# Alternating the w matmuls of one edge group with the sum matmuls of an older group

### Which function is being tuned?

```python
h = jax.nn.silu(edge_scalars @ fcW1 * (1.0 / np.sqrt(RAD)))
w = h @ fcW2 * (1.0 / np.sqrt(HID))
wA, wB, wC, wD = (w[:, :64], w[:, 64:128], w[:, 128:160], w[:, 160:192])
xs = f_s[edge_src]
xv = f_v[edge_src]
...
outA = wA * xs * y0
outD = wD * jnp.einsum('eud,ed->eu', xv, y1) * INV3
outB = wB[:, :, None] * xs[:, :, None] * y1[:, None, :]
outC = wC[:, :, None] * xv * y0[:, :, None]
edge_feat = jnp.concatenate([outA, outD, outB.reshape(-1, MUL0 * 3), outC.reshape(-1, MUL1 * 3)], axis=1)
agg = jax.ops.segment_sum(edge_feat, edge_dst, num_segments=n)
```

### Which lines change?

In step i TensorE now does the first `w` matmul of group i-1, the sums of block 0 of group i-2, the second `w` matmul, block 2, the third, block 3, the fourth, block 4; then layer 0's second `h` matmul, and last the sums of block 1. The waits for the older group's products and for the window's release stand ahead of block 0, between the first and the second `w` matmul. The instructions are the same.

```diff
+                            def weigh(n, m):
+                                s1 = (s - 1) % 2
+                                return nc.tensor.matmul(w_ps[s1][:, m * (TG // HALVES) + n, 0:wn],
+                                                        h[last][s1][m * hid:(m + 1) * hid, n * P:(n + 1) * P],
+                                                        wo[m * hid:(m + 1) * hid, :])
+
+                            def windows(at, lo, width, kinds):
+                                s2 = (s - lag) % 2
+                                for t in range(TG):
+                                    ins = nc.tensor.matmul(at, prod[s2][:, t, lo:lo + width], hot[s2][:, t, kinds, :],
+                                                           start=t == 0, stop=t == TG - 1)
+                                return ins
+
+                            tiles = [(n, m) for n in range(TG // HALVES) for m in range(HALVES)]
+                            win, W = win_ps, EDGE_WIN
+                            sums = [(win[0:MID, 0:W], 0, MID, slice(0, 1)), (win[0:SC, W:(1 + XYZ) * W], PW, SC, slice(1, 1 + XYZ))]
+                            for c in range(XYZ):
+                                sums.append((win[SC:MID, (1 + c) * W:(2 + c) * W], PV + c * VC, VC, slice(0, 1)))
                             if live(i - 1, NG):
-                                s1 = (s - 1) % 2
                                 at_least(pe, active[last], i)
                                 at_least(pe, made, (i - 2) * K)
-                                for n in range(TG // HALVES):
-                                    for m in range(HALVES):
-                                        ins = nc.tensor.matmul(w_ps[s1][:, m * (TG // HALVES) + n, 0:wn],
-                                                               h[last][s1][m * hid:(m + 1) * hid, n * P:(n + 1) * P],
-                                                               wo[m * hid:(m + 1) * hid, :])
-                                ins.then_inc(weighed, 1)
+                                weigh(*tiles[0])
+                            if live(i - lag, NG):
+                                at_least(pe, made, (i - lag + 1) * K)
+                                at_least(pe, added, i - lag)
+                                windows(*sums[0])
+                            if live(i - 1, NG):
+                                weigh(*tiles[1])
+                            if live(i - lag, NG):
+                                windows(*sums[2])
+                            if live(i - 1, NG):
+                                weigh(*tiles[2])
+                            if live(i - lag, NG):
+                                windows(*sums[3])
+                            if live(i - 1, NG):
+                                weigh(*tiles[3]).then_inc(weighed, 1)
+                            if live(i - lag, NG):
+                                windows(*sums[4])
                             if w_mid and live(i, NG):
                                 at_least(pe, active[0], i + 1)
                                 nc.tensor.matmul(h_ps[0:HALVES * hid, 0:HC], wm[:, :], h[0][s % 2][:, :]).then_inc(hidden[1], 1)
                             if live(i - lag, NG):
-                                s2 = (s - lag) % 2
-                                at_least(pe, made, (i - lag + 1) * K)
-                                at_least(pe, added, i - lag)
-                                win, W, q, to = win_ps, EDGE_WIN, prod[s2], hot[s2]
...
-                                for at, lo, width, kinds in sums:
-                                    for t in range(TG):
-                                        ins = nc.tensor.matmul(at, q[:, t, lo:lo + width], to[:, t, kinds, :],
-                                                               start=t == 0, stop=t == TG - 1)
-                                ins.then_inc(summed, 1)
+                                windows(*sums[1]).then_inc(summed, 1)
                             own.pe(pe, i, s, r)
```

More of the change, by code:

```diff
@@ L911, in step @@
                             if live(i - lag, NG):
-                                s2 = (s - lag) % 2
-                                at_least(pe, made, (i - lag + 1) * K)
-                                at_least(pe, added, i - lag)
-                                win, W, q, to = win_ps, EDGE_WIN, prod[s2], hot[s2]
-                                sums = [(win[0:MID, 0:W], 0, MID, slice(0, 1)), (win[0:SC, W:(1 + XYZ) * W], PW, SC, slice(1, 1 + XYZ))]
-                                for c in range(XYZ):
-                                    sums.append((win[SC:MID, (1 + c) * W:(2 + c) * W], PV + c * VC, VC, slice(0, 1)))
-                                for at, lo, width, kinds in sums:
-                                    for t in range(TG):
-                                        ins = nc.tensor.matmul(at, q[:, t, lo:lo + width], to[:, t, kinds, :],
-                                                               start=t == 0, stop=t == TG - 1)
-                                ins.then_inc(summed, 1)
+                                windows(*sums[1]).then_inc(summed, 1)
                             own.pe(pe, i, s, r)
```

### What did one profiled run look like?

How to read it: one execution, slowest core, us unless ns; L and a number is a source line. 1 busy time by engine, 2 the same in 40 slices (tenths; PEclk the granted TensorE clock), 3 DMA queues, 4 the chain that set the end, 5 groups by cost and what they waited for, 6 DMA issues and landing times. The chain is left out here.

```text
span 9677.8 us, 183998 instructions
## 1 busy us (share of the span) xinstructions
PE 7866.5 (81%) x53213; PEld 6278.8 (65%) x53213; DVE 4798.7 (50%) x14528; ACT 3147.1 (33%) x8806; POOL 4559.8 (47%) x4226
## 2 busy tenths in 40 slices
PE   6777777767777778799999988999994888888888
PEld 4555555556666566577777777777773745766666
DVE  4433333334444444455655655555565874444444
ACT  2222222222222222344544545445450022222222
POOL 2444444435554544555665665566550004544444
PEclk9767676666666766566776777677677956777777
DMA  1111111111111111233333333333324601111111
GB/s 55 42 40 39 39 40 38 41 35 48 47 45 44 47 45 43 62 61 60 64 63 61 65 63 63 62 62 65 61 59 112 186 12 44 45 45 44 45 46 40
DMA packets 725316, 526.68 MB, mean 54 GB/s; under 512 B 239146, under 2 KB 672282, under 8 KB 724546
## 3 DMA queue, kind: packets, MB, share of 16 engines
q0 software_dynamic: 263424, 321.38, 15.7%
q1 hardware_dynamic: 461762, 203.68, 8.0%
HBM read 429.10 MB, written 95.52 MB: 54 GB/s over the span
## 5 line engine op out<-in xcount | busy, mean ns | idle before, releaser
L877 POOL DMA_INDIRECT l_edge_g<-node_table,l_edge_idx x2352 | 2339.6, 995 | 1823.8 <-issue 716.6
L921 PE MATMUL l_edge_win_ps<-l_edge_hot,l_edge_prod 128*32 128x40 f32 (+2 forms) x23520 | 2327.7, 268 | 824.5 <-issue 622.7
L921 PEld LDWEIGHTS l_edge_win_ps<-l_edge_hot,l_edge_prod 128*32 128x32 f32 (+2 forms) x23520 | 2094.3, 162 | 1159.7 <-issue 1069.2
L935 ACT ACTIVATE l_edge_h<-l_edge_h_ps 128x256 f32<-128x256 f32 (+1 forms) x784 | 341.1, 435 | 3895.6 <-PE l_edge_h_ps L897 1848.9
L1801 POOL DMA_INDIRECT att_g<-node_table,att_ends x784 | 1227.8, 1566 | 238.8 <-issue 238.8
L1794 POOL DMA_INDIRECT att_g<-node_table,att_ends x784 | 776.3, 990 | 1081.0 <-issue 1052.5
L751 DVE TENSOR_TENSOR sums_T<-sums_T,l_edge_win_ps 96x160 f32 x588 | 187.0, 318 | 2153.4 <-PE l_edge_win_ps L921 950.5
L1821 PE MATMUL att_turn<-ident,sums_T 128*128 128x128 f32 (+1 forms) x4704 | 981.8, 370 | 211.4 <-ACT att_score L1950 101.8
L1821 PEld LDWEIGHTS att_turn<-ident,sums_T 128*128 128x128 f32 (+1 forms) x4704 | 746.3, 187 | 411.0 <-issue 145.2
L904 PEld LDWEIGHTS l_edge_w_ps<-l_edge_wo,l_edge_h 64*128 64x128 f32 (+1 forms) x4704 | 648.3, 232 | 438.5 <-issue 419.6
L904 PE MATMUL l_edge_w_ps<-l_edge_wo,l_edge_h 64*128 64x192 f32 (+1 forms) x4704 | 886.6, 417 | 55.2 <-issue 53.9
(11 more groups left out here) (259 smaller groups left out, 12237.8 us busy)
## 6 DMA issues: line engine op xcount, KB each, us to landing
l_messages<-att_rows SPq DMA_DIRECT2D x196, 320.0 KB, 2.5
sum_msg<-l_messages SPq DMA_DIRECT2D x196, 320.0 KB, 3.5
l_edge_g<-node_table,l_edge_idx POOLq DMA_INDIRECT x2352
att_g<-node_table,att_ends POOLq DMA_INDIRECT x1568
att_ea<-in_edge_attr_T SPq DMA_DIRECT2D x196, 64.0 KB
l_scores<-att_score SPq DMA_DIRECT2D x784, 2.0 KB
node_table<-l_tail_rows SPq DMA_DIRECT2D x147, 80.0 KB
l_edge_idx<-in_src_groups SPq DMA_DIRECT2D x588, 2.0 KB
```

What stands on the lines that cost most here:

```text
L877: pool.indirect_dma_start(g[s][:, t, :], None, rows_of, bass.IndirectOffsetOnAxis(idx[s][:, t:t + 1], 0)).then_inc(fetched[s], 16)
L921: ins = nc.tensor.matmul(at, q[:, t, lo:lo + width], to[:, t, kinds, :], start=t == 0, stop=t == TG - 1)
```

### How long did it take before?

| what | value |
|---|---|
| time, median of 3 runs | 9636.75 us (9586.85 to 9657.0) |
| profiled execution | 9679.51 us, span 9677.8 us |
| TensorE matmul (PE) busy | 7866.5 us, 81% |
| TensorE weight load (PEld) busy | 6278.8 us, 65% |
| VectorE busy | 4798.7 us, 50% |
| ScalarE busy | 3147.1 us, 33% |
| GpSimd busy | 4559.8 us, 47% |
| mean granted TensorE clock | 0.715 |

### Faster or slower?

The edit cost 14.0% of the run time.

The changed kernel takes 10988.79 us (median of 10 runs, 10912.0 to 11025.12) against 9630.28 us, a ratio of 1.140 (95% interval 1.137 to 1.144): 14% slower. The profiled execution has a span of 10989.5 us and a mean granted clock of 0.616.

The account below looks back on a forecast made before the run. The prediction took TensorE's matmul chain to bound the edge passes. To 9637 us it added 134 us, half of a 267 us lost pairing with the rest returned, for about 9770 us, range 9500 to 10000 us.

Parts of the forecast that it names:

- a lost pairing of 267 us in layers 0 and 1: Edge passes, layers 0 and 1: w matmuls parted by sums no longer run side by side, 0.75 + 0.61 us times 196 groups.
- TensorE bounds the edge passes: Edge passes: TensorE's chain of matmuls hardly waits for data, so its time per group and how often it is held back count.
- layer 3 should hardly move: Layer 3's edge pass: w matmuls read 100 partitions and can't be paired, so parting them should cost hardly anything.
- half of the loss would come back through fewer gaps: Layers 0 and 1: thinner w work is held back less, shrinking gaps of 483 and 319 us; half of 267 us returns.
- the later end of `w` costs only slack: Edge passes: w ending later costs VectorE slack, not time, since most of its products run under the remaining sums.

### Why the direction was right and the size wrong

**The main cause.** TensorE sets the pace of the three edge passes, and splitting the four `w` matmuls makes each group longer on TensorE itself. In layer 1 at the slow clock (granted 0.50) four lone `w` matmuls, each between sums, take 3.74 us, where the undivided block took 1.58 us, and a group takes 10.12 us instead of 7.69 us. Over the three layers, 2.58 + 2.43 + 1.02 us more per group at the slow clock, times 196 groups, make 1182 us, an estimate beside the 1312 us that the profiled span grew (9677.8 to 10989.5 us). By layer it is rougher: 506, 476 and 200 us for layers 0, 1 and 3, which grew by 438, 583 and 305 us. With the four matmuls kept together, but the waits and the order of the sums as in the change, the kernel took 9627.93 us, 0.998 of the kernel before.

**Two parts of the cost, told apart.** The first is the lost pairing in layers 0 and 1. Two `w` matmuls that read different halves of the partitions, placed together between sums, took 0.94 us, as long as one alone (0.93 us); two of the same half took 1.57 us. With two pairs of different halves the kernel took 9812.56 us, with two pairs of the same half 10260.17 us: 447 us for the pairing alone. The Trainium skill states this in "TensorE: Matmul & The Clock Gate", section "Why this matters for your kernels": matmuls of few rows run concurrently when each lies in a row group of its own. The trace agrees, with 0.94 us against 1.57 us.

The second part is paid for each return, or visit, to `w`. A second `w` matmul of the same half adds 1.57 - 0.94 = 0.63 us, while a lone one takes 0.93 us: a visit costs some 0.30 us by itself. Four lone matmuls are three visits more than one block and lose two pairings, so by this estimate `w` grows by 3 x 0.30 + 2 x 0.63 = 2.16 us per group, and 3.74 - 1.58 = 2.16 us is what layer 1 shows. The sums, cut up as well, add 5.23 - 4.96 = 0.27 us. In layer 3, where nothing pairs, a `w` matmul takes 0.68 us in the block of four and 0.80 to 0.94 us alone, 0.88 us more for the four, and the layer went from 1621 to 1926 us.

From two pairs of the same half to four single matmuls no pairing is left to lose; there are two more visits per group, and the release of `w` comes one block of sums later. The time still went from 10260 to 10989 us, 729 us. At the slow clock the group of layer 1 grew from 9.40 to 10.12 us and that of layer 3 from 9.96 to 10.55 us, which times 196 is 257 us; these two layers grew by 594 us, while their granted clock fell from 0.61 to 0.50 and from 0.69 to 0.57. So the two visits at the slow clock account for less than half of what these two layers grew; the rest came along with the lower granted clock.

The Trainium skill has a rule for the visits in "TensorEngine Tiling (Array Packing)", section "Key Properties": "Changing tiling mode (not just tile) drains the TensorE". The traces agree in direction. In layer 1, where the `w` matmuls use half of the rows and the sums all of them, TensorE's weight loading stood idle for 0.44 us behind each lone `w` matmul. In layer 3 a `w` matmul uses 100 rows: ahead of sums with 96 weight columns the loading went on without a pause and the matmul took 0.80 us, ahead of sums with 32 columns it stood idle for 0.44 us and the matmul took 0.92 to 0.94 us. No run tried the mode by itself, so that it is the cause isn't shown.

**The prediction, step by step.** The forecast of 9770 us added a lost pairing of 267 us in layers 0 and 1, nothing for layer 3, and took half of the 267 us as coming back. That TensorE bounds the edge passes, and that parting `w` loses the pairing in layers 0 and 1, was right. The price of the pairing was not: 267 us came from the difference in busy time between the `w` records of layers 0 and 1 and those of layer 3, an average over stretches at both clocks and with overlapped records. The run that removes only the pairing measured 447 us.

That layer 3 should hardly move was wrong, by 305 us. The prediction had no term for a `w` matmul that follows sums: it priced the four as they stand in a block, while each visit costs some 0.30 us at the slow clock as well, 0.88 us for the three in layer 3.

That half of the loss would come back through fewer gaps was wrong. The gaps did go: TensorE was occupied 1992 of 2100 us in layer 0. But the granted clock went with them. Busy share times granted clock is 0.73 x 0.71 = 0.52 in layer 0 before and 0.95 x 0.55 = 0.52 after; in layer 1 0.79 x 0.69 = 0.54 became 0.93 x 0.50 = 0.47. The product, an estimate of the clock that TensorE used, did not rise without the gaps, so the gaps of before were no reserve. The trace of the kernel before shows where they stood (TensorE in layer 1):

```profile
3043.24 2.81 PE L921 MATMUL l_edge_win_ps<-l_edge_hot,l_edge_prod 128*96 128x40 f32 x40
...
3052.00 3.84 PE L921 MATMUL l_edge_win_ps<-l_edge_hot,l_edge_prod 128*96 128x40 f32 x20 [3.46 <-issue]
```

The first group's sums took 2.74 us, in a stretch with a granted clock of 0.99. The next group's began after a gap of 3.46 us and took 9.02 us with more gaps, to 3061.02, at a clock of 0.50; without gaps they take 4.96 us at that clock (from 3064.34 on). The gaps followed the fast stretch here, and the profile names nothing that TensorE waited for in them.

That the later end of `w` costs only slack held as far as the trace shows: TensorE waited 180.8 us for VectorE ahead of the sums, against 199.1 us before, and was occupied in 93 to 99% of the stretches. VectorE itself waited 2660 us for `w`, against 288 us before. No run moved the release alone to where the change has it; with two pairs it came one block of sums earlier and the kernel took 9812.56 us. A late release isn't free in general: in the order of before, with the waits moved ahead of `w` and its release moved behind two blocks of sums, the kernel took 10251.66 us, with 865 us of TensorE waiting.

**What stays open.** Why the granted clock fell to about 0.5 in layer 1, and why the losses there and in layer 3, 583 and 305 us, are more than 196 times what a group grows at the slow clock (476 and 200 us), and in layer 0 less (438 against 506 us), was not isolated. What a visit is paid for inside TensorE, and a release as late as in the change without the splitting, were not tried.

### What carries over to other kernels?

Keep matmuls that use part of the rows together, with both halves in one block: count the visits to them and not only their number, and price a visit from a matmul that stands alone between others. The gaps on TensorE at a clock of 0.7 were no room for more work here. Comparing the same group at one clock level in both traces, times the groups, came to 1182 of 1312 us in the sum, but missed a single layer by up to 107 us.

### What did the runs show of the hardware that was not expected?

Lower, lower, upper, upper in one undivided block took 1.59 us at the slow clock, as long as the alternating block (1.58 us) and as long as two of the same half that stand alone (1.57 us). So the upper two cost next to nothing there although no lower-upper neighbours but the middle ones exist; neighbours need not alternate as long as no sums stand between them. The trace has two `w` records under way in the first 0.1 us of that block (2239.02 to 2239.12 us), as a pair of different halves has, where a pair of the same half has one (3050.63 to 3050.73 us). It looks as if the two halves ran side by side as two chains; which half a record belongs to isn't shown.

With TensorE almost always occupied in layer 1 (93%), the granted clock was 0.50, the lower of its two levels (1.2 GHz); before, with more gaps (79% busy), it was 0.69. The Trainium skill says in "TensorE: Matmul & The Clock Gate", section "What's actually happening", that activity releases the throttle; with this work the trace does not agree, by the numbers just given.
